# Both batches' softmax attention as one stream, with the other stages of the next half batch spread between its steps

## What was changed

The softmax steps of both batches become one list, cut in four parts (query blocks 0 to 3 and 4 to 7 of each batch). Before the first part only the first half batch goes through sigmoid attention, FFN and projection. `spread` then merges each part with a list of side steps in proportion to assumed weights: with the first part the second half batch's attention, FFN and projection, with the second part the second FFN of the first half and everything that the next batch's first half needs, and so on; the last half's second FFN ends the program alone. Three rows of `max` steps stand before an `exp`: ahead of (batch 0, block 0), (0, 4) and (1, 4). `stack` steps stand behind the last projection of the half that they copy. Sigmoid steps of one or two heads stay together, with no `exp` between them. Memory is laid out anew: two slots of stacked queries (`NQS`) and not three, five probability buffers (`NPB`) and not six, one set of split queries (`hi`, `qT_lo`) and not two, one PSUM accumulator for `pv` and not two in turn. Diff, cut to its core:

```diff
...
-NQS = 3
+NQS = 2
 RS = 64
 NPAIR = 3
-NPB = 6
-WORK = 2 * HA * T + 4 * TPC * CH + KT * CH
+NPB = 5
+NAW = 4
 NKST = sum(2 * P * (a + 1) for a in range(NT // 2))
+STAGE = G * 2 * P * NQS
...
+WORK = dict(exp=0.6, max=0.6, mt=0.6, pv=1.0, ot=0.6, tt=0.6, wo=1.8)
...
+    def attend(b, c, per):
+
+        side = []
+        for m in range(c * HA, c * HA + HA, per):
+            heads = range(m, m + per)
+            side += [do(0.5, "qT", b, m) for m in heads]
+            side += [use(1.7, "act", "sig", b, m, i) for m in heads for i in range(0, TPC * (c + 1), 2)]
+            for m in heads:
+                side += weigh(b, m)
+        return side
...
+    def weigh(b, m):
+        c = m // HA
+        return [do(0.22 * (t + 1), "av", b, m, t) for t in range(TPC * c, TPC * (c + 1))] + [do(1.0, "weigh", b, m)]
...
+    def ffn(b, f, c):
+        side = [use(3.5, "dve", "logits", b, f, c), do(4.0, "soft", b, f, c), use(1.5, "act", "rT", b, f, c),
+                use(1.5, "dve", "ins", b, f, c, 0), use(3.0, "dve", "ins", b, f, c, 1)]
+        for t in range(TPC * c, TPC * (c + 1)):
+            side += [use(2.1, "dve", "out", b, f, t)]
+            if f == 0:
+                side += [do(0.7, "stats", b, 2, t)]
+            elif t % 2 == 1:
+                side += [do(0.2, "store", b, t - 1)]
+        return side
+
+    def project(b, c):
+        side = [do(1.5, "norm", b, 2, c)] + [do(0.9, "apply", b, 2, t) for t in range(TPC * c, TPC * (c + 1))]
+        side += turn(b, 2, c) + [use(3.4, "act", "k", b, c), use(0.6, "act", "v", b, c), do(0.0, "keys", b, c)]
+        return side + [use(3.4, "dve", "q", b, c, k) for k in range(KT)]
...
+    def mixed(b, c):
+        return (norm(b, 0, c) + mixed_rest(b, c))
+
+    def mixed_rest(b, c):
+        return (turn(b, 0, c) + values(b, c) + attend(b, c, 2 - c) + norm(b, 1, c) + turn(b, 1, c) + ffn(b, 0, c)
+                + project(b, c))
+
+    def reload(b, c):
+        return [do(0.2, "load", b, t) for t in range(TPC * c, TPC * (c + 1), 2)]
+
+    def tail(b, c):
+        return norm(b, 3, c) + turn(b, 3, c) + ffn(b, 1, c)
...
+    def spread(main, side):
+
+        whole = [max(sum(weight(e) for e in main), 1e-9), max(sum(w for w, _, _ in side), 1e-9)]
+
+        done = [0.0, 0.0]
+        main, side = list(main), list(side)
+        held = False
+        while main or side:
+            if main and (not side or done[0] / whole[0] <= done[1] / whole[1]) and not (held and main[0][1] == "exp"):
+                e = main.pop(0)
+                softmax(e)
+                done[0] += weight(e)
+            else:
+                w, kind, f = side.pop(0)
+                f()
+                done[1] += w
+                held = kind == "sig" and side[0][1] == "sig"
+
+    def after(main, e):
+
+        n = main.index(e) + 1 if e in main else 0
+        for x in main[:n]:
+            softmax(x)
+        return main[n:]
+
+    def run(side):
...
+    parts = softmax_events()
...
+    first = attend_alone(0)
+    run(first[:4])
     unit("dve", "small", 0)
     step("channel_scales")
     step("sign")
+    run(norm(0, 0, 1)[:TPC])
+    run(first[4:])
+    step("pad")
+    run(norm(0, 0, 1)[TPC:])
+    unit("dve", "wT", 0, 0)
+    unit("dve", "wT", 0, 1)
+    step("fix")
+    run(norm(0, 1, 0) + turn(0, 1, 0) + ffn(0, 0, 0) + project(0, 0))
+    step("stack", 0, 0)
+    step("stack", 0, 1)
     for b in range(B):
+        side = [] if b == 0 else tail(b - 1, 1) + reload(b, 1)
+        side += mixed_rest(b, 1) if b == 0 else mixed(b, 1)
+        spread(after(parts[2 * b], ("unit", "wo", b - 1, NT - 1)), side)
+        step("stack", b, 2)
+        step("stack", b, 3)
+        side = tail(b, 0)
+        if b + 1 < B:
+            side += reload(b + 1, 0) + mixed(b + 1, 0)
+            side += [do(0.2, "stack", b + 1, 0)]
+        main = after(parts[2 * b + 1], ("unit", "wo", b, TPC - 1))
+        if b + 1 < B:
+            cut = next(n for n, e in enumerate(main) if e[0:3] == ("unit", "max", b + 1))
         else:
+            cut = len(main)
+        spread(main[:cut], side)
+        spread(main[cut:], [])
         if b + 1 < B:
+            step("stack", b + 1, 1)
+    run(tail(B - 1, 1))
     return units, events
 
 
...
+    burst = {}
+    for b0, q0, b1, q1 in ((0, 0, 0, TPC), (0, TPC, 1, TPC), (1, TPC, 1, NT)):
+        blocks = [(b, qt) for b in range(B) for qt in range(NT) if (b0, q0) <= (b, qt) < (b1, q1)]
+        low = start[blocks[0]]
+        at, room_left = len(groups), 0
+        first = []
+        for b, qt in reversed(blocks):
+
+            lead, rate = (2, MAX_RATE + (qt == 2)) if b > 0 and qt in (2, 3) else (LEAD, MAX_RATE)
+            if at > start[b, qt] - lead:
+                at, room_left = start[b, qt] - lead, rate
+            us = [("mt", b, qt)] + [("max", b, qt, c, g) for c in reversed(range(qt // TPC + 1)) for g in reversed(range(G))]
+            for u in us:
+                if room_left == 0:
+                    at, room_left = at - 1, rate
+                (extra[at] if at >= low else first).insert(0, ("unit",) + u)
+                if u[0] == "max":
+                    room_left -= 1
+        burst[low] = first
+    cuts = [start[b, q] for b in range(B) for q in (0, TPC)] + [len(groups)]
...
+    for lo, hi in zip(cuts, cuts[1:]):
+        ev = []
+        ahead = list(burst.get(lo, []))
+        if ahead and waiting:
+            for g in waiting:
+                put(ev, ("pv",) + g)
+            waiting = []
+            for _, e in late:
+                ev += [e] + ahead[:2]
+                ahead = ahead[2:]
+            late.clear()
+        ev += ahead
+        for n in range(lo, hi):
+            ahead = extra[n]
+            waiting.append(groups[n])
+            exps = [("unit", "exp") + groups[n] + (gp,) for gp in range(2)]
+            for what in GROUP_ORDER:
+                if what == "exp":
+                    put(ev, exps.pop(0))
+                elif what == "max" and ahead:
+                    put(ev, ahead.pop(0))
+                elif what == "pv" and len(waiting) > LAG:
+                    put(ev, ("pv",) + waiting.pop(0))
+            for e in ahead:
+                put(ev, e)
+        if hi == len(groups):
+            for g in waiting:
+                put(ev, ("pv",) + g)
+            waiting = []
+            ev += [x[1] for x in late]
+        parts.append(ev)
+    return parts
...
+                elif b > 0:
+                    eng.wait_ge(filled, last_exp(b - 1, 2 * (a + NT // 2 - NQS) + 1)["k"] + 1)
...
-                    for part, q in enumerate((qT_hi[:, a // 2, :, :], qT_lo[a // 2], qT_hi[:, a // 2, :, :])):
+                    for part, q in enumerate((hi, qT_lo, hi)):
...
-                            eng.wait_ge(filled, unit_of["ot", b, qt - 1, half]["k"] + 1)
-                        eng.activation(otS[:, half, :], aux[half][:, :], ACT.Copy).then_inc(ot_ready, 1)
+                        if (b, qt, half) > (0, 0, 0):
+                            eng.wait_ge(filled, halves[2 * (b * NT + qt) + half - 1]["k"] + 1)
+                        eng.activation(otS[:, :], aux[0][:, :], ACT.Copy).then_inc(ot_ready, 1)
...
-                if kt == 0 and qt * 2 + half >= 2:
-
-                    eng.wait_ge(ot_ready, (b * NT + qt) * 2 + half - 1)
+                if kt == 0 and (b, qt, half) > (0, 0, 0):
+
+                    eng.wait_ge(ot_ready, (b * NT + qt) * 2 + half)
...
```

More of the change, by code:

```diff
@@ L69, in step @@
         events.append((kind,) + args)
[L71 to L75, removed]
-    def turn(b, l, c):
[L78 to L116, removed]
+    def do(work, kind, *args):
+        return (work, kind, lambda: step(kind, *args))
+    def use(work, who, kind, *args):
+        return (work, kind, lambda: unit(who, kind, *args))
+    def norm(b, l, c):
+        tiles = range(TPC * c, TPC * (c + 1))
+        return ([do(0.7, "stats", b, l, t) for t in tiles] + [do(1.5, "norm", b, l, c)]
+                + [do(0.9, "apply", b, l, t) for t in tiles])
+    def turn(b, l, c):
+        return [use(1.0, "act", "turn", b, l, t) for t in range(TPC * c, TPC * (c + 1), 2)]
@@ new lines, in attend, with attend_alone @@
+    def attend(b, c, per):
[7 more added lines that the diff above has]
+        return side
+    def attend_alone(b):
+        side = []
+        for m in range(HA):
+            side += [do(0.5, "qT", b, m)] + [use(1.7, "act", "sig", b, m, i) for i in range(0, TPC, 2)]
+            side += weigh(b, m - 1) if m > 0 else []
+        return side + weigh(b, HA - 1)
@@ new lines, in reload, with softmax, weight @@
+    def reload(b, c):
+        return [do(0.2, "load", b, t) for t in range(TPC * c, TPC * (c + 1), 2)]
+    def tail(b, c):
+        return norm(b, 3, c) + turn(b, 3, c) + ffn(b, 1, c)
+    def softmax(e):
+        if e[0] == "unit":
+            unit("act" if e[1] in ("exp", "tt") else "dve", *e[1:])
+        else:
+            step(*e)
+    def weight(e):
+        return WORK[e[1] if e[0] == "unit" else e[0]]
```

(210 more changed lines are left out.)

248 lines of the change are left out of this document (117 added, 131 removed).

## The computation

```python
x = x + _L0_attn_a_ref(_layernorm(x), bv_q, bv_k, bv_v)
x = x + _L0_ffn_ref(_layernorm(x), weight, bias, gate_w, in_channel_scale, out_channel_scale)
x = x + _L0_attn_b_ref(_layernorm(x), Wqkv, Wo)
x = x + _L0_ffn_ref(_layernorm(x), weight, bias, gate_w, in_channel_scale, out_channel_scale)

# attn_a: 4 heads of 128, Q, K, V = xh times a sign vector each
attn = jnp.where(causal, jax.nn.sigmoid(scores * 4.0), 0.0)
out = jnp.einsum('bhts,bshd->bthd', attn, V)
# attn_b: 32 query heads of 16, one key and one value head
qkv = hidden_states @ Wqkv
scores = jnp.where(causal[None, None], scores + alibi[None], NEG_INF)
probs = jax.nn.softmax(scores, axis=-1)
attn = jnp.einsum('bhqk,bkd->bqhd', probs, v).reshape(B, S, H)
return attn @ Wo
# ffn: 8 experts, softmax routing that scales the inputs and outputs of one product
routing = jax.nn.softmax(xf @ gate_w.T, axis=1)
out = xf * (routing @ in_channel_scale) @ ste_sign(weight).T * (routing @ out_channel_scale) + bias
```

## The kernel as it stood

| | before |
|---|---|
| time, median of 3 | 1137.47 us (1137.2 to 1139.88) |
| profiled execution, its own time | 1142.31 us |
| its span | 1140.6 us |
| TensorE busy (PE) | 978.0 us, 86% |
| TensorE weight loads (PEld, overlap PE) | 521.9 us |
| VectorE busy (DVE) | 632.3 us, 55% |
| ScalarE busy (ACT) | 455.1 us, 40% |
| GpSimd busy (POOL) | 122.1 us, 11% |
| mean granted TensorE clock | 0.857 of full speed |
| chain that ended last | PE 62%, DVE 12%, issue 11%, ACT 10% |

### Profiler output for the unedited kernel

How to read it: one execution, slowest core, us unless ns; L and a number is a source line. 1 busy time by engine, 2 the same in 40 slices (tenths; PEclk the granted TensorE clock), 3 DMA queues, 4 the chain that set the end, 5 groups by cost and what they waited for, 6 DMA issues and landing times.

```text
span 1140.6 us, 14705 instructions
## 1 busy us (share of the span) xinstructions
PE 978.0 (86%) x5951; PEld 521.9 (46%) x5951; DVE 632.3 (55%) x965; ACT 455.1 (40%) x548; POOL 122.1 (11%) x165
## 2 busy tenths in 40 slices
PE   3899988898888989898868998899998888989975
PEld 2676744643433333433645674545433333334433
DVE  5523534887485768533344253539874776683323
ACT  2334122034555565556423422210545564656631
POOL 4421201100000000200504102010000000001020
PEclk9889879678999989888887896885899999988886
DMA  8000016140040000002020000442200300000100
GB/s 228 1 1 1 1 22 103 29 73 2 1 72 6 1 2 1 3 6 69 1 74 1 1 1 1 72 77 43 37 1 15 62 2 1 2 3 1 37 1 37
DMA packets 36732, 31.05 MB, mean 27 GB/s; under 512 B 9765, under 2 KB 31281, under 8 KB 36602
## 3 DMA queue, kind: packets, MB, share of 16 engines
q1 hardware_dynamic: 30464, 25.71, 11.9%
q10 hardware_dynamic: 6202, 4.42, 1.5%
HBM read 8.61 MB, written 4.19 MB: 11 GB/s over the span
## 4 chain that ended last, share of the span: by engine, by line
PE 62%; DVE 12%; issue 11%; ACT 10%; POOL 2%; DMA 1%; ACTq 1%; DVEq 0%; POOLq 0%
PE aux L843 12%; PE pair L973 9%; ACT pb L798 8%; PE pair L949 6%; PE pair L888 6%; PE pair L999 6%; PE pair L919 5%; PE aux L829 4%; PE pair L927 3%; DVE xn L1077 2%; DVE nmx L1197 2%; PE pair L897 2%; DVE st L1108 2%; PE pair L989 1%; DVE mx L1197 1%
## 5 line engine op out<-in xcount | busy, mean ns | idle before, releaser
L798 ACT ACTIVATE pb<-pair 128x1024 f32<-128x1024 f32 x288 | 288.9, 1024 | 282.5 <-PE pair L973 161.0
L1197 DVE TENSOR_REDUCE mx<-pair 128x2 f32<-128x1024 f32 (+3 forms) x256 | 249.5, 1020 | 63.3 <-PE pair L955 37.4
L949 PE MATMUL pair<-kst_all,qs 64*128 64x512 f32 (+3 forms) x768 | 178.8, 471 | 11.6 <-DVE nmx L1197 3.8
L973 PE MATMUL pair<-qs,kst_all 64*128 64x512 f32 x576 | 141.6, 506 | 34.8 <-ACT pb L798 33.0
L843 PE MATMUL aux<-pb,vb 128*32 128x512 f32 x1152 | 164.3, 644 | 0.0
L973 PEld LDWEIGHTS pair<-qs,kst_all 64*128 64x128 f32 x576 | 54.8, 195 | 143.0 <-ACT pb L798 69.4
L949 PEld LDWEIGHTS pair<-kst_all,qs 64*128 64x128 f32 x768 | 83.5, 214 | 53.6 <-DVE mx L1197 19.0
L1197 DVE TENSOR_REDUCE nmx<-pair 128x2 f32<-128x256 f32 (+3 forms) x128 | 97.6, 818 | 8.0 <-PE pair L955 6.9
L637 POOL TENSOR_TENSOR rstd<-ve,neghalf 128x4 f32<-128x4 f32 x16 | 16.2, 1014 | 801.5 <-DVE ve L1070 801.5
L888 PE MATMUL pair<-work,xnT 128*128 128x512 f32 (+1 forms) x192 | 79.3, 562 | 3.7 <-DVE work L1116 3.5
L927 PE MATMUL pair<-xnT,wqkv 128*128 128x512 f32 x128 | 71.4, 722 | 4.9 <-ACT xnT L739 4.9
(11 more groups left out here) (142 smaller groups left out, 942.4 us busy)
## 6 DMA issues: line engine op xcount, KB each, us to landing
qs<-qT_hi SPq DMA_DIRECT2D x128, 64.0 KB, 2.4
x<-in_L_attn_a_x_dram SPq DMA_DIRECT2D x8, 512.0 KB, 3.7
qs<-narrow SPq DMA_DIRECT2D x32, 128.0 KB, 4.7
out_dram<-x SPq DMA_DIRECT2D x8, 512.0 KB, 2.9
qs<-q_early SPq DMA_DIRECT2D x32, 64.0 KB, 2.4
qs<-h_split SPq DMA_DIRECT2D x32, 64.0 KB, 2.4
signs<-in_L_ffn_weight_dram ACTq DMA_DIRECT2D x1, 1024.0 KB, 7.3
wqkv<-in_L_attn_b_Wqkv_dram ACTq DMA_DIRECT2D x8, 128.0 KB, 5.2
```

The lines of the kernel that those rows point to most:

```text
L798: eng.activation(pb[:, n % NPB, :, :], bank[:, :, :], ACT.Exp).then_inc(act_took, 1)
L949: mm = eng.matmul(bank[:, i, 0:w], qs[mine, qt // 2 % NQS, g, qt % 2 * P:(qt % 2 + 1) * P], kst[qt // 2][mine, c * CH:c * CH + w], start=T ...
L973: mm = eng.matmul(bank[:, i, :], kst[qt // 2][mine, kt * P:(kt + 1) * P], qs[mine, qt // 2 % NQS, g:g + GQ, qt % 2 * P:(qt % 2 + 1) * P], ...
L1197: eng.tensor_reduce(o, bank[:, :, 0:w], AX.X, ALU.max, negate=True).then_inc(dve_took, 1)
```

## On the chip

Run time went up by 20.0%.

The changed kernel takes 1364.42 us (median; 1359.12 to 1376.66) against 1137.68 us of the kernel before, measured beside it: 1.200 times as long (95% interval 1.192 to 1.209).

A forecast was written before the change was run, and what follows sets the result against it. TensorE was taken to bound the kernel: 912 us busy, plus idle time of 72 (start), 60 (later copies), 18 (end) and 45 (softmax), gave 1107 us, with a range of 1045 to 1165 us.

The forecast's parts named there:

- busy time 912: TensorE over the whole kernel: 839 us of work at full clock, run at an estimated mixture clock of 0.92, takes 912 us.
- idle time at the start 72: TensorE idle at the start: 39 us as before, 20 for the stack copy, 13 for lost cover, 72 us.
- copies at the later seams 60: Uncovered stack copies at block 4 of both batches and batch 1's first block: 60 us for the three.
- end 18: TensorE idle at the kernel's end: stays 18 us, its chain being unchanged.
- idle time in the softmax 45: TensorE idle inside the softmax: falls from 71 us to an estimated 45, as side products fill it.
- The way to end slower: Softmax: bursts of row maxima hold clock at 0.87, in-order waits keep 71 us idle; 1185 us; chance of slower 0.29.

## Looking back

### Why the prediction was wrong

The prediction was faster, 1107 us; the kernel takes 1364 us, 230 us more than the 1134 us of the kernel before in the runs beside the experiments. The main cause is that the new order takes the lead time from what the next softmax blocks need first, their copied queries and their row maxima. Each half batch's projection is the last of the side steps, so the copy of its queries into the stack begins when the softmax steps beside it run out, and TensorE waits 17 to 24 us for the copy at each of five such places, called seams here. The row maxima that need the copy for block 4 can no longer run ahead between exponentials and stand in a row. In the kernel before neither happened at block 4. With both made cheap (from the third stack on 3 of its 28 copies, and row maxima over every 16th column only) the changed kernel takes 1170 us, 194 us less; the kernel before, which has no wait for copies, gets 41 us from the short maxima.

The 230 us in measured parts, each good to a few us: 76 us for the copies at the seams (1364 to 1288 us with the copies cut alone); 62 us for maxima beyond what they cost before (short maxima alone took 103 us from the changed kernel, to 1261 us, and 41 us from the kernel before, to 1093 us); 15 us that only fall when both are cheap (194 against 76 + 103); and 77 us that stay. The 15 us look like busy time of TensorE: cutting the copies took nothing from it while the maxima were long (1020.5 to 1024.0 us) and 16 us once they were short (973.6 to 957.4 us). The 62 us are not all at the seams: of the 92 us between the profiles with long and short maxima, 35 us lie in the two rows of maxima before block 4, most of the others in the stretches where maxima run beside other steps. In the spans the 77 us that stay are 83 us: 35 us more idle time of TensorE at the start, 15 in the middle (from soon after the first row maxima to the FFN that ends alone), 5 at the end, and 28 us of busy time.

The terms of the prediction's sum against the profile: busy time 912, measured 1020; idle time at the start 72, measured 73; copies at the later seams 60, measured 76; end 18, measured 16; idle time in the softmax 45, measured 173.

Point by point:

- **The seam waits were seen and roughly sized.** The prediction counted 20 us of copying at the start and 60 us at three further places. The trace shows 99.5 us at five places, 23.6 of them at the start. The missed one, 21 us, is batch 1's second stack: with two slots its copy waits for the last exponential of batch 0, and its maxima are due soon after. The Trainium skill ("DMA: Bandwidth & Descriptors", "Specifications") puts the first-byte latency of a DMA from the SP queue at about 0.6 us. No row here shows a first byte by itself. What makes the 20 us is the issuing: the trace has some 0.6 us for issuing one of most pieces, 0.9 us for the four first ones, 28 pieces one after another, and 2.4 us from issue to landing.
- **The start was sized well.** Predicted were 72 us of idle time, 39 from before, 20 for the copy and 13 for lost cover. Measured are 73 us up to 150 us of the span, where the first wait for queries ends, 23.6 of them that wait. The reason that the prediction gave, that only one half batch is there to cover its own FFN and projection, fits the plan, but no run tested it.
- **Idle time in the softmax was the step that failed most.** The prediction let it fall from 71 to 45 us, as side products would fill it, and let the 34 us between the batches vanish without a term of their own. Measured, apart from the seam waits, it is 1165 - 916 - 76 = 173 us between 150 and 1315 us of the span, 142 of them inside the four merged stretches. Two things were wrong. First, the row maxima: their steps in a row before block 4 were there in the diff, but no term of the sum had them. In these rows TensorE follows VectorE, and a step takes 1.1 us of which TensorE waits 0.3. Second, merging was taken to fill gaps for nothing. With copies and maxima made cheap, TensorE is still idle for 121 us of the middle, 5 of them for copies, and busy for 87.3% of it; in the kernel before with the same maxima it is idle for 106 us and busy for 87.4%. The wait for exponentials fell (33 to 19 us in the changed kernel), but side steps brought waits of their own into the merged stretches: 13.5 us for the scaled queries of the sigmoid attention, 11 us for normed rows and 10 us for the split FFN inputs.
- **Busy time was the other failed step: one clock for the whole kernel.** The prediction divided 839 us of work by a clock of 0.92 to get 912 us; it is 1020.5 us. The work itself hardly moved: busy time times granted clock, stretch by stretch, comes to 868 us, 3% more. The merged stretches do run at 0.89 to 0.93, as predicted, but the start (0.79), the seams (0.56 to 0.70), the rows of maxima (0.55) and the end (0.62) pull the mean to 0.835. Short maxima took 47 us from busy time (1020.5 to 973.6 us), but about as much in the kernel before (978.0 to 929.7 us, loosely, since the first of these is a profile at a clock of 0.857 and other executions of that kernel ran near 0.90). So the maxima keep the clock down in both kernels, and they do not explain why the changed kernel has more busy time than the other.
- **The way to end slower was named, and sized too small.** The prediction's 1185 us, itself above its range, had maxima in bursts that pace TensorE, in-order waits, and a clock of 0.87. The first is shown, the second only in the waits listed above. As the main cause in-order waits are refuted: with each part's side steps put behind its softmax steps the kernel is slower still, 1439 us for 1364, and 1281 for 1170 with cheap copies and maxima.
- **What stays open.** How the 77 us that stay divide was read from two profiles only; no run changed the start alone, and what keeps 28 us of busy time above the kernel before is not known. Why the maxima cost more than before, beyond the two rows, was not tested. The smaller buffers (one accumulator for the values, two slots of queries) were not undone; the trace has 3 us of waits for the accumulator, and one of the seam waits, 21 us, goes with the two slots.

### What to carry to other kernels

When a long stage is merged with the preparation of the next one, look first at what the next stage needs at its very beginning. Spreading the preparation evenly puts its last product, here the projection, at the very end, and takes the lead time from everything behind it: a copy of 20 us that other work had covered, and the row maxima that used to run ahead. The Trainium skill says that interleaving stages with different limits may help ("Perfetto Trace Analysis", "Optimization Strategy"); here merging was worth 75 to 110 us against running the same steps apart, but nothing against an order that already filled TensorE to 87%. Compare with the filling that the old order reached, not with its idle time.

### What the runs showed of the hardware

The clock's part was larger than expected. In the rows of maxima, where TensorE works for 0.8 us and waits for 0.3 us by turns, the granted clock was 0.55, near the lower of its two levels (1.2 of 2.4 GHz); at the seams, with hardly any work, it was 0.56 to 0.70, and in the merged stretches 0.89 to 0.93. Cutting the copies at the seams left TensorE's busy time about where it was (1024.0 for 1020.5 us). Short maxima alone, with the same products, raised the mean clock from 0.835 to 0.862 and took 47 us from the busy time and 45 us from the idle time. So here a VectorE that paces TensorE cost in two ways, in waits and in slower products. In the rows before block 4 themselves the clock rose only to 0.61 and 0.80, so it was not the maxima alone that kept it down.

A row maximum of 128x1024 took 1.22 us in both kernels, one of 128x256 0.42 us. The Trainium skill lists this reduction with a single speed only ("VectorE: DVE Perf Modes", "The perf-mode tier table (the rule you actually need)"); no run here shows another.
